# Expert sums moved from VectorE to ScalarE and GpSimd, a late softmax division, and a re-ordered middle

## The chip, the core and the metric

One core of one Trainium2 chip runs the whole program. The metric is device time in microseconds (us) of one launch; the median of 3 runs of the kernel before is 758.73 (755.66 to 761.65). The engines have one instruction stream each: PE (TensorE, matmul, with PEld its weight loads), DVE (VectorE), ACT (ScalarE), POOL (GpSimd) and SP (SyncE, which here only issues DMAs). An engine works strictly in the order of its stream and meets the others at semaphores.

## The reference, cut to what matters

The input x is [4, 256, 128] in float32; the kernel treats it as two halves of 512 tokens. Four blocks follow each other, each an attention and a feed-forward, both behind a layernorm and both added to x with a tanh gate:

```python
x = x + tanh(g_xattn[k]) * attention_k(layernorm(x), ctx, ctx)
x = x + tanh(g_ffn[k])   * feed_forward_k(layernorm(x))
```

What the change touches: attention 1 is a softmax over *heads* inside one token, so 16x16 scores of heads with 8 elements each; it needs no other token. Feed-forward 1 has six experts, two of them chosen for each token, and a shared one; feed-forward 2 has eight experts of width 256, two chosen. All experts are computed for all tokens and weighted:

```python
scores = einsum('bsqd,bskd->bsqk', qh, kh) / sqrt(hd)   # attention 1, causal over heads
out = einsum('bsqk,bskd->bsqd', softmax(scores), vh)
y = y + ge[:, e:e+1] * (silu(x @ w1[e]) * (x @ w3[e])) @ w2[e]   # feed-forwards 1 and 2, for each e
```

Attention 0 has relative positions, attention 2 is an mLSTM (gates, scans and a decay matrix), attention 3 is a retention with a norm per head, and the last feed-forward is four mixture layers in a row (moe0 to moe3).

## The kernel before, in words

Each half (hf = 0 or 1) runs through the chain att0, ffn0, att1, ffn1, att2, ffn2, att3, moe0 to moe3. Within a half these depend on each other, between halves nothing does: while one half is in a latency-bound attention, PE should have matmuls of the other. The text `ORDER` at the top of the kernel is the schedule: a list of steps such as `ffn1.0: y3` (part y3 of ffn1, half 0). Every engine walks the same list in its own function and issues its share of each step, so `ORDER` fixes all queues at once. `plan` walks the list too and deals out the eight PSUM banks in rings: "a" is drained by ACT, "d" by DVE, "s" and "o" are for outputs. From ffn1.1 up to moe0.1 ring "o" is the single bank 6. Before PE writes to a bank it waits until the previous use is drained.

The steps needed here:

- **att1.** With distance dl = query head minus key head, POOL multiplies XN by the context shifted by dl heads (step `x<dl>` or `scores`, L656, four buffers), DVE reduces each product to scores (`s<dl>`, L1441). Distances in `OWN_DISTANCES` are multiplied by DVE itself (L1435). Then DVE takes the maximum (L1763), subtracts it (L1764), ACT takes the exponential (L806), DVE sums (L1767), inverts (L1768) and multiplies all 1024 scores of each partition (L1769). Then for each distance DVE makes weighted values (`v<dl>` or `body1`, L1452, seven buffers), and PE adds them up through an identity matmul (function `weighted`). `body2` adds the sum to X (L1424), `tail` is the layernorm: DVE statistics, a power on POOL (L607), DVE again (L1336).
- **ffn0.** `head` makes masks, `body1` and `body2` the experts' first matmuls (`first`) and second ones (`then`), into one output bank.
- **ffn1, ffn2.** `hx` transposes the normed half (PE) and ACT copies it to XT; `hl` computes router logits; `t0` to `t3` are the choice of experts on DVE; `u<k>` is a gate and an up matmul (PE), Silu (ACT, L715) and their product (DVE, L1808); `y<e>` is the down matmul into bank 6 and its weighting: four DVE instructions, one for each 128 tokens, read the bank, multiply by the expert's weight and add into `acc` (L1823; L1816 copies the shared expert's). `last` adds `acc` to X, `n0` to `n3` are the layernorm.
- **att2.** `hg` gate matmuls, `flog` (ACT: Abs, Exp, Ln), `g0` to `g5` scans on DVE, `em` (ACT), `cols`, `rows<h>` (PE, ACT Exp with a table that Silu does not share, L839), `sc`, `val`, `out`, `mv`, `m0` to `m5`.
- **att3.** `k`, `hq` make rotated keys and queries on DVE, split in three bf16 parts, which SP restacks by DMA; `off`, `diag`, `ret`, `tok` are the retention; `rn0` to `rn7` the norm per head (DVE, with one ACT square root, L720, before rn6); `px`, `pl`, `p0` to `p6` the projection, residual and two norms.
- **moe.** `head`, `lg`, `wt` router; `h<e><c>` first matmuls with Gelu (ACT), `y<e>` second ones, `bias` seven POOL instructions and one on DVE.

## Time and profile before

| what | value |
|---|---|
| median of 3 runs | 758.73 us (755.66 to 761.65) |
| the profiled execution | 757.63 us, its span 755.8 us |
| PE busy | 657.6 us (87%), mean granted clock 0.923 |
| DVE busy | 473.8 us (63%) |
| ACT busy | 291.7 us (39%) |
| POOL busy | 132.0 us (17%) |

The span is what the profile records; the execution's own time is 1.8 us longer. A busy share is an average over stages: in the first 28 us and in parts of the middle PE is idle, elsewhere it never stops. The granted clock is the part of TensorE's full speed (2.4 GHz) that it was given; 0.5 is the lower level, 1.2 GHz.

### The profile page before, as it was taken

To read this page: it belongs to the slowest core of one execution; us is meant where nothing else is said; L and a number is where in the kernel's file an instruction comes from. 1 tells how busy PE (TensorE), PEld (TensorE's weight loads), DVE (VectorE), ACT (ScalarE), POOL (GpSimd) and SP (SyncE) were. 2 spreads that over 40 slices of the span, in tenths; PEclk is the share of its full clock that TensorE was granted. 3 is DMA by queue.
4 is the path that set the end of the run, shared out by engine and by line. 5 is a ranking of instruction groups with operands and counts; after the bars stand their busy time and mean duration, and the time that the engine had idled before them with its cause. 6 is when DMAs were issued, how large, how long until landed. Compare 5 with 4: busy or idle time off the path is not lost.

```text
span 755.8 us, 11941 instructions
## 1 busy us (share of the span) xinstructions
PE 657.6 (87%) x4626; PEld 461.7 (61%) x4626; DVE 473.8 (63%) x1362; ACT 291.7 (39%) x532; POOL 132.0 (17%) x145
## 2 busy tenths in 40 slices
PE   4589999899775798489999985797699999999997
PEld 2477767575643465355656663466477667767766
DVE  5357778418689656646686668635893585574632
ACT  1257767434032165233222321542442344343341
POOL 4300001005042100101000001400251043141510
PEclk9659999899978889889999997799699999999999
DMA  4630004130000000400011002200000300200000
GB/s 131 159 89 2 1 2 157 56 167 1 0 1 0 1 0 1 166 1 1 1 42 43 2 1 82 58 2 1 0 2 1 111 1 1 112 1 1 2 15 14
DMA packets 12008, 27.07 MB, mean 36 GB/s; under 512 B 816, under 2 KB 10288, under 8 KB 10800
## 3 DMA queue, kind: packets, MB, share of 16 engines
q1 hardware_dynamic: 11808, 26.17, 10.7%
q8 instruction: 37, 0.61, 0.3%
q10 hardware_dynamic: 144, 0.13, 0.1%
q14 instruction: 19, 0.16, 0.1%
HBM read 19.38 MB, written 0.52 MB: 26 GB/s over the span
## 4 chain that ended last, share of the span: by engine, by line
PE 74%; DVE 17%; ACT 3%; issue 2%; POOL 1%; DMA 1%; SPq 1%; DVEq 0%; ACTq 0%
PE bank L878 74%; DVE V L1336 3%; POOL RS L607 1%; DVE arena L1823 1%; DVE arena L1917 1%; DVE st L1329 1%; DVE W_scratch L1960 1%; DMA er<-W_scratch 1%; DVE base L1978 1%; ACT hidden L715 1%; ACT XT L715 1%; DMA X<-x_dram 0%; DVE X L1424 0%; SPq L527 0%; DVE XN L1637 0%
## 5 line engine op out<-in xcount | busy, mean ns | idle before, releaser
L715 ACT ACTIVATE hidden<-bank,small 128x512 f32<-128x512 f32 x154 | 105.6, 687 | 126.7 <-PE bank L878 126.6
L878 PE MATMUL bank<-arena 128*128 128x512 f32 (+1 forms) x288 | 123.9, 572 | 4.6 <-issue 2.7
L878 PEld LDWEIGHTS bank<-arena,hidden 128*128 128x128 f32 x1024 | 117.9, 192 | 10.4 <-issue 9.3
L878 PE MATMUL bank<-arena,hidden 128*128 128x128 f32 x1024 | 118.5, 275 | 0.0
L607 POOL TENSOR_TENSOR RS<-VE,mhalf 128x4 f32<-128x4 f32 (+1 forms) x20 | 24.0, 1199 | 512.8 <-DVE VE L1633 261.1
L878 PE MATMUL bank<-XT,W_scratch 128*128 128x512 f32 x200 | 99.6, 636 | 0.0
L1960 DVE SCALAR_TENSOR_TENSOR W_scratch<-bank,comb,W_scratch 128x128 f32<-128x128 f32 x128 | 36.0, 343 | 78.1 <-PE bank L878 77.8
L878 PEld LDWEIGHTS bank<-arena 128*128 128x128 f32 (+1 forms) x288 | 50.4, 187 | 56.2 <-issue 50.6
L878 PEld LDWEIGHTS bank<-W_scratch,hidden 128*128 128x128 f32 x560 | 66.6, 192 | 19.1 <-issue 11.8
L878 PE MATMUL bank<-W_scratch,hidden 128*128 128x128 f32 x560 | 69.3, 277 | 5.7 <-DVE hidden L1808 2.8
L878 PEld LDWEIGHTS bank<-XT,W_scratch 128*128 128x128 f32 x200 | 37.9, 204 | 37.9 <-issue 33.2
L715 ACT ACTIVATE gated<-bank 128x512 f32<-128x512 f32 x46 | 27.2, 596 | 69.9 <-PE bank L878 64.8
L1808 DVE TENSOR_TENSOR hidden<-bank,gated 128x512 f32<-128x512 f32 x46 | 31.4, 689 | 23.9 <-PE bank L878 15.8
L878 PE MATMUL bank<-small,hidden 128*128 128x128 f32 x256 | 37.8, 281 | 4.7 <-ACT hidden L715 1.6
L1823 DVE SCALAR_TENSOR_TENSOR arena<-bank,comb,arena 128x128 f32<-128x128 f32 x104 | 29.2, 343 | 13.6 <-PE bank L878 13.3
L878 PEld LDWEIGHTS bank<-small,hidden 128*128 128x128 f32 x256 | 27.4, 140 | 15.2 <-issue 11.8
L878 PE MATMUL bank<-q,er 49*128 49x32 bf16 (+1 forms) x512 | 22.2, 259 | 11.7 <-DMA er<-W_scratch 8.1
L764 ACT ACTIVATE hidden<-bank,negmax 128x128 f32<-128x128 f32 x64 | 23.6, 369 | 20.0 <-DVE negmax L1706 20.0
L765 ACT ACTIVATE hidden<-bank,negmax 128x256 f32<-128x256 f32 x64 | 30.5, 476 | 0.0
L1917 DVE TENSOR_SCALAR arena<-turned,small 128x512 f32<-128x512 f32 x32 | 24.8, 802 | 7.8 <-PE bank L878 6.0
L878 PEld LDWEIGHTS bank<-q,er 49*128 49x128 bf16 x512 | 21.7, 121 | 12.2 <-issue 12.2
L715 ACT ACTIVATE XT<-bank 128x512 f32<-128x512 f32 x12 | 7.2, 596 | 54.9 <-PE bank L878 54.9
(242 smaller groups left out, 982.4 us busy)
## 6 DMA issues: line engine op xcount, KB each, us to landing
arena<-w_dram SPq DMA_DIRECT2D x4, 2048.0 KB, 7.7
W_scratch<-w_dram SPq DMA_DIRECT2D x1, 3072.0 KB, 10.2
q<-hidden SPq DMA_DIRECT2D x12, 128.0 KB
W_scratch<-w_dram SPq DMA_DIRECT2D x1, 1536.0 KB, 6.7
k<-W_scratch SPq DMA_DIRECT2D x12, 128.0 KB
q<-W_scratch SPq DMA_DIRECT2D x12, 128.0 KB
W_scratch<-w_dram SPq DMA_DIRECT2D x1, 1344.0 KB, 9.5
small<-small_dram SPq DMA_DIRECT2D x1, 1319.5 KB, 15.5
```

Of the source, the lines that this page charges most:

```text
L607: pool.tensor_tensor(RS[:, 0:n], VE[:, 0:n], mhalf[:, 0:n], ALU.pow).then_inc(rstd_ready, 1)
L715: act.activation(dst, src, func, **kw).then_inc(act_drained, 1)
L764: act.activation(pr_[:, 0:P], BANK[turn.bank][:, 0:P], ACT.Exp, bias=negmax[:, n % 4, 0:1])
L765: act.activation(pr_[:, P:3 * P], BANK[turn.bank][:, P:3 * P], ACT.Exp, bias=negmax[:, n % 4, 1:2]).then_inc(score_drained, 1)
L878: return pe.matmul(dst, lhsT, rhs, start=start, stop=stop, is_transpose=turn or None, skip_group_check=True)
L1329: last = dve.bn_stats(st6[:, t, :], src[:, t, :])
L1336: last = dve.tensor_scalar(dst[:, t, :], src[:, t, :], mv[:, t, 0:1], RS[:, t:t + 1], ALU.subtract, ALU.mult)
L1808: dve.tensor_tensor(hidden[:, e % 2, c, :], b_, gated[:, k % 2, :], ALU.mult).then_inc(dve_drained, 1)
L1823: last = dve.scalar_tensor_tensor(acc[:, t, :], y[:, t, :], w, acc[:, t, :], ALU.mult, ALU.add)
L1917: dve.tensor_scalar(xe[e % 2], turned[:, hf, :], sm("lng")[:, k:k + 1], sm("lnb")[:, k:k + 1], ALU.mult, ALU.add).then_inc(xe_ready[hf], 1)
L1960: last = dve.scalar_tensor_tensor(znew[:, t, :], BANK[turn.bank][:, t * D:(t + 1) * D], comb[:, t * E3 + e:t * E3 + e + 1], znew[:, t, :], ...
L1978: settle(dve.tensor_tensor(base[hf][:, :, :], base[hf][:, :, :], bc(sm("g3b")[:, l * E3:(l + 1) * E3], [P, T, E3], 1), ALU.add))
```

## The change

1. **Experts of ffn1 and ffn2.** In `y<e>` ACT reads the bank and writes the weighted output: four Copy activations of 128x128 with a scale per token (one of 128x512 for the shared expert), into `acc` for the first expert and into one of two buffers for the others. POOL then adds the buffer to `acc`. DVE has nothing to do in `y<e>`; in `last` it waits for POOL's final add.
2. **att1.** The multiplication of all scores by the inverted sum is dropped; the output is multiplied by it instead (from PSUM into `own`), and a second instruction adds it to X. Half 0 now runs in `x` and `s` steps as half 1 did, and half 1 takes five distances on DVE, as half 0 did.
3. **ffn0.** `body2` is only `first` of the last expert; a new `body3` holds the second matmuls of two experts and the residual.
4. **ORDER** is another list from ffn0 to moe1.0. From moe1.0's last experts on it is the same.

The core of the diff:

```diff
-OWN_DISTANCES = (range(2, H, 3), ())
+OWN_DISTANCES = (range(2, H, 3), range(2, H, 3))
...
+    weighted_out = [hidden[:, 0, 2 + s, :].rearrange("p (t d) -> p t d", t=T) for s in range(2)]
...
@@ gpsimd
+                if name in ("ffn1", "ffn2") and part[0] == "y" and part != "y0":
+                    e = int(part[1:])
+                    pool.wait_ge(out_drained, turns[name, hf, "o", "y", e].drained)
+                    pool.tensor_tensor(acc, acc, weighted_out[e % 2], ALU.add).then_inc(part_added, 1)
+                    pool.wait_ge(part_added, seen(part_added))
...
@@ scalar
+                if name in ("ffn1", "ffn2") and part[0] == "y":
...
+                    if e >= 3:
+                        act.wait_ge(part_added, seen.last(part_added) - 2)
+                    act.wait_ge(out_filled, turn.filled)
+                    y = BANK[turn.bank].rearrange("p (t d) -> p t d", t=T)
+                    if g == E1 and name == "ffn1":
+                        last = act.activation(dst, y, ACT.Copy)
+                    else:
+                        for t in range(T):
+                            last = act.activation(dst[:, t, :], y[:, t, :], ACT.Copy,
+                                                  scale=combs[hf][:, t * R + g:t * R + g + 1])
+                    last.then_inc(out_drained, 1)
...
@@ tensor
                     if part == "body2":
                         pe.wait_ge(act_drained, at["a", "masked", 1].drained)
                         first(1, turned[:, 1, :])
+                    if part == "body3":
                         then(1)
                         then(2)
...
@@ vector
-                if part == "scores" and hf == 0 or part == "soft":
+                if part == "soft":
                     dve.wait_ge(expd1, seen(expd1))
                     settle(dve.tensor_reduce(mx, sc1, AX, ALU.add))
                     settle(dve.reciprocal(mx, mx))
-                    settle(dve.tensor_tensor(sc1, sc1, bc(mx, [P, T, H, H], 3), ALU.mult))
...
-                    residual(name, hf, BANK[turn.bank].rearrange("p (t d) -> p t d", t=T)).then_inc(score_drained, 1)
+                    dve.tensor_tensor(own[:, :, :].rearrange("p t (h e) -> p t h e", e=HD),
+                                      BANK[turn.bank].rearrange("p (t h e) -> p t h e", t=T, e=HD),
+                                      bc(mx, [P, T, H, HD], 3), ALU.mult).then_inc(score_drained, 1)
                     dve.wait_ge(score_drained, turn.drained)
+                    settle(residual(name, hf, own))
...
-                if name in ("ffn1", "ffn2") and part[0] == "y":
-                    e = int(part[1:])
-                    turn = at["o", "y", e]
-                    dve.wait_ge(out_filled, turn.filled)
...
-                                last = dve.scalar_tensor_tensor(acc[:, t, :], y[:, t, :], w, acc[:, t, :],
-                                                                ALU.mult, ALU.add)
-                    last.then_inc(out_drained, 1)
-                    dve.wait_ge(out_drained, turn.drained)
                 if name in ("ffn1", "ffn2") and part == "last":
-                    settle(residual(name, hf, acc))
+                    for e in range(1, E):
+                        seen(part_added)
+                    dve.wait_ge(part_added, seen.last(part_added))
+                    last = residual(name, hf, acc)
+                    last.then_inc(acc_taken, 1)
+                    dve.wait_ge(acc_taken, seen(acc_taken))
```

The places of the list that the prediction speaks of, before and after:

```diff
-ffn0.0: tail att1.0: scores ffn0.1: body2 att1.0: body1 body2 tail
-ffn1.0: hx ffn0.1: tail att1.1: x0 ffn1.0: hl t0 t1 ...
+ffn0.1: body2 ffn0.0: tail att1.0: x0 ... s15 scores soft v0 ... v15 body2 tail ffn0.1: body3 ffn1.0: hx hl
+t0 t1 u0 t2 u1 y0 ffn0.1: tail ffn1.0: u2 y1 att1.1: x0 x1 x3 s0 x4 ffn1.0: u3 y2 ...
-s12 s13 s14 ffn1.0: y4 u6 att1.1: s15 scores ffn1.0: y5 y6 att1.1: soft v0 v1 v2 v3 v4 ffn1.0: last n0 att1.1: v5
-ffn1.0: n1 att1.1: v6 ... v15 ffn1.0: n2 n3 att1.1: body2 tail att2.0: hx hg flog g0 g1 g3 ffn1.1: hx
+s12 s13 s14 s15 scores soft ffn1.0: y5 y6 att1.1: v0 v1 v2 v3 v4 ffn1.0: last n0 n1 n2 att1.1: v5 ...
+v11 ffn1.0: n3 att2.0: hx att1.1: v12 v13 v14 v15 body2 att2.0: hg flog att1.1: tail att2.0: g0 ffn1.1: hx hl t0 t1
-att2.0: m3 att2.1: g3 att2.0: m4 att2.1: g4 g5 em cols rows0 rows1 att2.0: m5 n0 n1 n2 n3 ffn2.0: hx att2.1: sc0g0
-sc1g0 rows2 val0g0 ffn2.0: hl t0 t1 att2.1: rows3 val1g0 sc0g1 sc1g1 out0 mv0 ... ffn2.0: u0 t2
+att2.1: cols rows0 att2.0: n2 n3 ffn2.0: hx att2.1: rows1 sc0g0 sc1g0 rows2 val0g0 ffn2.0: hl t0
+att2.1: rows3 val1g0 ffn2.0: t1 att2.1: sc0g1 ffn2.0: u0 att2.1: sc1g1 ...
-ffn2.1: y6 att3.0: ret6 ret7 tok3 rn0 ... rn7 ffn2.1: y7 last n0 n1 att3.0: px ffn2.1: n2
-att3.0: pl p0 ffn2.1: n3 att3.0: p1 p2 p3 p4 att3.1: hx k att3.0: p5 p6 att3.1: hq v hg moe0.0: head lg wt h00
+off7 diag14 diag15 ret6 ret7 tok3 rn0 rn1 rn2 rn3 rn4 ffn2.1: y6 att3.0: rn5 rn6 rn7 ffn2.1: y7 att3.0: px pl
+ffn2.1: last n0 n1 n2 n3 att3.1: hx att3.0: p0 p1 p2 att3.1: k att3.0: p3 p4 att3.1: hq v att3.0: p5 p6 moe0.0: head
+att3.1: hg gate moe0.0: lg att3.1: off0 diag0 diag1 off1 moe0.0: wt h00 ...
-moe0.0: tail att3.1: ret7 tok3 rn0 ... rn7 moe1.0: head lg att3.1: px pl p0 p1 p2 p3 p4 moe1.0: wt h00 ...
+att3.1: ... ret7 moe0.0: h33 att3.1: tok3 rn0 ... rn4 moe0.0: y2 att3.1: rn5 rn6 moe0.0: bias att3.1: rn7 moe0.0:
+y3 att3.1: px moe0.0: last tail moe1.0: head lg wt h00 h01 att3.1: pl p0 p1 p2 p3 p4 p5 moe1.0: h02 h03 att3.1: p6
```

## Rows read from the trace of the kernel before

**Rows 1.** Stretch, us, busy PE, PEld, DVE, ACT, POOL; granted clock, DMA share, GB/s.

```profile
220.00:240.00 20.00, 15.78 (x76) 10.04 (x76) 19.16 (x49) 4.53 (x7) 7.13 (x12) 0.99 0.00 1
240.00:260.00 20.00, 12.55 (x46) 7.93 (x47) 16.25 (x51) 1.39 (x2) 2.20 (x3) 0.75 0.00 0
340.00:360.00 20.00, 20.00 (x93) 11.80 (x90) 13.42 (x39) 6.71 (x11) 2.90 (x1) 1.00 0.00 1
481.00:482.00 1.00, 1.00 (x2) 0.34 (x1) 0.62 (x4) 0.85 (x2) 0.09 (x1) 0.50 0.09 20
500.00:550.00 50.00, 39.65 (x380) 28.31 (x379) 32.35 (x99) 19.29 (x29) 6.89 (x7) 0.86 0.00 1
```

**Rows 2.** Timeline of PE: start, us, work, in brackets the idle time before, its releaser.

```profile
188.11 7.08 PE L878 MATMUL bank<-W_scratch,hidden 128*128 128x128 f32 x62
...
197.15 2.65 PE L878 MATMUL bank<-arena,small 128*128 128x512 f32 x6 [1.73 <-DVE arena L1452]
...
209.58 0.69 PE L878 MATMUL bank<-small,XN 128*128 128x128 f32 x2 [4.60 <-DVE XN L1336]
...
245.87 4.66 PE L878 MATMUL bank<-arena,small 128*128 128x512 f32 x6 [7.50 <-DVE arena L1452]
...
257.94 1.08 PE L878 MATMUL bank<-CT,small 128*64 128x256 f32 x4 [0.69 <-ACT XT L715]
...
265.03 1.88 PE L878 MATMUL bank<-small,XT 128*128 128x6 f32 x8 [2.92 <-ACT XT L715]
...
323.77 2.90 PE L878 MATMUL bank<-W_scratch,small 128*128 128x512 f32 x4 [0.87 <-ACT W_scratch L839]
...
338.33 0.92 PE L878 MATMUL bank<-XT,CT 32*128 32x256 f32 x8 [0.83 <-DVE W_scratch L1851]
...
456.05 1.12 PE L878 MATMUL bank<-small,arena 128*128 128x128 f32 x4 [4.71 <-DVE arena L1569]
...
534.21 1.87 PE L878 MATMUL bank<-small,turned 128*128 128x4 f32 x8 [4.18 <-ACT turned L715]
```

**Rows 3.** The chain of waits: the whole run of value steps of att1.0.

```profile
197.15 7.84 PE bank L878 x32
```

**Rows 4.** Timeline of DVE: start, us, work.

```profile
192.12 1.23 DVE L1769 TENSOR_TENSOR arena<-arena,sums 128x1024 f32<-128x1024 f32 x1
...
213.29 0.18 DVE L1793 TENSOR_TENSOR lg<-bank,small 128x24 f32<-128x24 f32 x1
...
214.62 1.25 DVE L1374 TENSOR_TENSOR rt<-lg 128x144 f32<-128x144 f32 x1
...
218.16 0.31 DVE L1379 TENSOR_TENSOR rt<-rt 128x144 f32<-128x144 f32 x1
...
245.03 1.79 DVE L1452 TENSOR_TENSOR arena<-CX,arena 128x512 f32<-128x512 f32 x3
```

**Rows 5.** Groups of instructions by line: busy us, mean ns of one, idle before.

```profile
L1823 DVE SCALAR_TENSOR_TENSOR arena<-bank,comb,arena 128x128 f32<-128x128 f32 x104 | 29.2, 343 | 13.6 <-PE bank L878 13.3
L1435 DVE TENSOR_TENSOR W_scratch<-XN,CX 128x448 f32<-128x448 f32 (+4 forms) x5 | 2.7, 543 | 0.0
L683 POOL TENSOR_TENSOR CX<-CX,W_scratch 128x512 f32<-128x512 f32 x16 | 20.5, 1281 | 1.3
```

**Rows 6.** Timeline: ACT in a decay step and at moe0.0's h00; SP's restack DMAs.

```profile
281.42 1.35 ACT L839 ACTIVATE W_scratch<-bank,a_tok 128x256 f32<-128x256 f32 x4
...
482.66 2.59 ACT L715 ACTIVATE hidden<-bank,small 128x512 f32<-128x512 f32 x4
...
474.59 3.86 SPq L527 DMA_DIRECT2D q<-W_scratch  x6
```

**Rows 7.** Timeline of DVE: both ends of the retention norm of att3.0, and p6 of att3.1.

```profile
449.27 0.69 DVE L1543 TENSOR_REDUCE arena<-W_scratch 128x64 f32<-128x512 f32 x1
...
455.30 0.69 DVE L1569 TENSOR_TENSOR arena<-W_scratch 128x512 f32<-128x512 f32 x1
...
546.11 4.55 DVE L1601 TENSOR_SCALAR XN<-X,mv,RS 128x128 f32<-128x128 f32 x4
```

More of the change, by code:

```diff
@@ L87 @@
-h02 h03 h10 h11 xe2 h12 att3.1: gate off0 diag0 diag1 off1 diag2 moe0.0: h13 zc xe3 y0 h20 h21 att3.1: diag3 moe0.0:
-h22 att3.1: ret0 off2 diag4 diag5 moe0.0: h23 y1 h30 att3.1: ret1 moe0.0: h31 h32 h33 att3.1: tok0 off3 diag6 diag7
-ret2 moe0.0: y2 bias att3.1: off4 diag8 diag9 ret3 tok1 off5 diag10 diag11 ret4 off6 diag12 moe0.0: y3 last att3.1:
-diag13 ret5 tok2 off7 diag14 diag15 ret6 moe0.0: tail att3.1: ret7 tok3 rn0 rn1 rn2 rn3 rn4 rn5 rn6 rn7 moe1.0: head
-lg att3.1: px pl p0 p1 p2 p3 p4 moe1.0: wt h00 h01 h02 h03 h10 h11 att3.1: p5 moe1.0: h12 att3.1: p6 moe1.0: h13
@@ new lines @@
+att3.1: hg gate moe0.0: lg att3.1: off0 diag0 diag1 off1 moe0.0: wt h00 h01 h02 h03 h10 h11 xe2 h12 h13 zc xe3 y0
+h20 att3.1: diag2 diag3 ret0 off2 diag4 diag5 ret1 moe0.0: h21 att3.1: tok0 off3 diag6 diag7 ret2 moe0.0: h22 h23 y1
+att3.1: off4 moe0.0: h30 h31 att3.1: diag8 diag9 ret3 moe0.0: h32 att3.1: tok1 off5 diag10 diag11 ret4 off6 diag12
+diag13 ret5 tok2 off7 diag14 diag15 ret6 ret7 moe0.0: h33 att3.1: tok3 rn0 rn1 rn2 rn3 rn4 moe0.0: y2 att3.1: rn5
+rn6 moe0.0: bias att3.1: rn7 moe0.0: y3 att3.1: px moe0.0: last tail moe1.0: head lg wt h00 h01 att3.1: pl p0 p1 p2
@@ L102 @@
+y3 last
 """
```

116 lines of the change are left out of this document (59 added, 57 removed).

## The prediction

> **What bounds the kernel now.** I read the stretches first, then PE's timeline for its gaps, then DVE's for what ends them. From 340 us for a hundred microseconds PE never stops (20.00 busy of 20.00) [rows 1]; what the change takes off DVE there is worth nothing. At 220 to 240 it is DVE that is full, 19.16 of 20, and PE idles; from 500 to 550 PE has 39.65 of 50, behind one serial chain. PE's gaps that a change of the middle can touch are listed [rows 2]: 1.73 and 4.60 us around att1.0, 7.50 before the values of att1.1, 2.92 before the logits of ffn1.1, 0.87 and 0.83 in att2.1, 4.71 after the retention norm of att3.0, 4.18 in that of att3.1. A gap costs twice: after one of 7.50 us the first six value matmuls took 4.66 us, after one of 1.73 us 2.65 [rows 2], and the mean granted clock of 240 to 260 is 0.75, of 500 to 550 0.86 [rows 1]: PE came back at the lower of its two levels (0.5, or 1.2 GHz). So I go through the order gap by gap. All times are those of the profiled execution, 757.63 us with a span of 755.8; the median of the three runs is 1.1 us above it.
>
> **Prices.** Experts: 104 DVE instructions are 29.2 us [rows 5], 1.12 for each four, and go. ACT has no such instruction; the nearest are four activations from PSUM with a scalar per partition in 1.35 us, two of them twice as wide, which is the upper end, and 0.65 for one of 128x512 (four in 2.59) [rows 6], the lower end for the same data in four pieces. I take 1.15, near the row with four in a series. POOL's addition is that of 1281 ns [rows 5]. Between 340 and 360 ACT is busy 6.71 of 20 and POOL 2.90 [rows 1]; three to four experts fall in 20 us of ffn2, 4 more for ACT and 5 for POOL: neither becomes the bound. Multiplying 1024 scores, 1.23 us [rows 4], is replaced by two 128x512 instructions where one stood, so +0.7: a gain of 0.5 for each half. Half 1's five own products are +2.7 on DVE [rows 5], POOL's share of them goes.
>
> **att1.0 to the start of ffn1.0.** Without then(1) and then(2) PE has nothing after 188.1. DVE can begin the values at 192.12, where the multiplication stood [rows 4], so PE starts at 192.85 instead of 197.15: 4.3 earlier, after a gap of 4.7 instead of 1.73. The value run took 7.84 [rows 3]; after such a gap I add 2.0 (4.66 less 2.65) and end at 202.7. Then body3, 7.3 us (62 of its 64 matmuls are 7.08 [rows 2]), to 210.0. The layernorm of att1.0, 4.60 us of idle PE before, is fully under it. hx of ffn1.0 comes at 210.0 against 209.58: **+0.4**, but at full clock.
>
> **ffn1.0 with att1.1.** Before, DVE worked from the logits (213.29) to the first value (245.03) [rows 4] without pause worth naming, 31.7 us. Now: less seven experts (24 of those 1.12/4 instructions, 6.7, and a copy of 0.7), less 1.2 for the multiplication, less 2.8 because att1.1's products no longer run beside the expert choice (three instructions at about 1.25 instead of 0.31 [rows 4]), plus 2.7 own products, plus 3.8 for the layernorm of ffn0.1 (4.60 less the residual), which used to lie in the 4.60 gap. That is 26.8, and I allow 1.5 for waits on Silu and on POOL's first product. Logits come at 212.5 (full clock), so the first value at 240.8: **-4.2**. Bank 6 costs here: y5's copy stands behind the exponential in ACT's queue, so y6 ends at 241.8 and PE's values begin then, again at the low level: 9.8 us and a transpose in their midst, gate matmuls of att2.0 at 253.0 against 257.94 [rows 2]. After these (2.8 us) DVE takes the gates, 0.5, then the tail of att1.1, 3.8; hx, ACT's copy, logits of ffn1.1 at 262.4 against 265.03: **-2.7**. POOL's last addition (ACT 1.15, POOL 1.28 after y6) ends near 244.3, as the fifth value is done; 0.6 of DVE wait, hidden by PE's value run.
>
> **ffn1.1 to ffn2.0.** PE-bound both times with the same work; a new gap of 1.9 us at sc1g0 (it follows sc0g0 directly after ACT's decay step, 1.35 us [rows 6]) replaces two of 1.2 and 0.8. So -2.7 stands up to the `cols` of att2.1, whose scan chain and its idle PE stay. Then hx stands in the 0.87 wait for ACT and u0 of ffn2.0 in the 0.83 wait for DVE [rows 2]: **-1.7** more. -4.4 at 340 us, carried through the saturated stretch.
>
> **att3.0 to moe0.0.** y6 moves behind tok3: the retention norm starts 2.0 earlier (449.27 before [rows 7]), but ACT's weighting of y6 and a table load of 1.28 stand before the square root, 0.8 back: px 1.3 earlier. DVE's y7 (1.12) is gone. `last` and the norm now precede p0, but run while px and pl do: the transposes of att3.1 come 2.5 earlier. I follow DVE: k from 461.3, hq from 466.5 to 471.0, p6 to 473.4, router logits to 478.2. The keys and queries are restacked by SP: before, its six DMAs began at 474.59 [rows 6] and the traffic was over by about 481.3, 6.7 later (DMA share 0.09 in that microsecond [rows 1]); now off0 stands before h00 and waits for them, until 475.8, which is in time. ACT begins h00 at 479.7 against 482.66 [rows 6], **-3.0**, with 1.5 us of matmuls of att3.1 already done: **-1.5**.
>
> **moe0.0, att3.1, moe1.0.** The norm chain of att3.1 (6.4 us from tok3 if it is like att3.0's, 449.27 to 456.0 [rows 7]) goes under y2 and y3, 3.6 us each: the 4.18 gap and 0.8 at tok3 go. In turn the tail of moe0.0 stands free: accumulate 1.13, layernorm 3.8, a gap of 4.4 and then low clock until about h01, and near 1 us before moe0.1's head. Before, 500 to 550 has 10.35 us of idle PE [rows 1], and I put the low clock (mean 0.86) at 4.2 more than full speed would need: 14.5. By my count now: 0.8 at tok2, 0.4 at ret7, 4.4, 0.7 for ACT's copy, 0.9 and 0.7 at moe0.1's head, 4.5 of low clock, 12.4: **-2.1**.
>
> **Sum:** -2.7 -1.7 -3.0 -1.5 -2.1 = -11.0. Against it stands POOL beside DVE. An instruction of 0.31 took 1.25 while POOL multiplied [rows 4], and four of att3.1's p6 4.55 (the same four take 1.11 elsewhere) beside the bias work [rows 7]. But beside saturated POOL, att1.0's five own products took 2.7 in all [rows 5], 0.3 each above a straight line. Eight additions fall on DVE's critical stretches (six in ffn1.0, two in the norm of att3.0): between 0 and 8 x 1.28; I take 0.3 each, nearest the row of like operations, 2.4. That leaves -8.6, so 749.0 in the profiled execution's terms; I name **749** and leave the 1.1 us of the median to the range.
>
> **Rivals.**
> *A, the lead is lost at hand-overs, and DVE is relieved where nothing waits for it* (chance 0.24): 755 to 760. Each `last` now ends ACT 1.15 + POOL 1.28 after the matmul instead of 1.12, four times 1.3 = 5.2, and the moved gaps of att1.0 and moe0.0 are as long as those they replace. By this -11.0 shrinks by 5.2 and by the 4.1 of the two reordered gaps, -1.7 or 756. For it: every gap I close reappears elsewhere, 4.60 as 4.7. Against: at three of the four `last` steps other work covers.
> *B, the lock* (0.12): slower. A DVE instruction with two inputs in SBUF waits for the whole of POOL's. 28 additions of 1.28 are 36 us; from 0.4 us each on the path the 11.0 are gone, at 0.64 (half an addition) it is 757.6 - 11.0 + 18 = 765. The place is ffn1.0 and the scans of att2. Against it: most of the 28 run under saturated PE. The Trainium skill (SBUF — State Buffer, Who interferes with whom) states this rule: the pair of ports is an exclusive lock, and the loser blocks for the full instruction. By it 1.25 for 0.31 [rows 4] is what one expects, and the trace agrees.
> *C, more than I count* (0.14): 740 to 745, if the gap before att1.0's values does not lower the clock (2.0) and additions cost nothing (2.4).
> Otherwise the forecast, 745 to 754 (0.50).
>
> **Numbers.** Range 741 to 761: the forecast, C without its lowest end, A whole, and of B the mildest part. About 1% can be told from no change, so the borders are 751.1 and 766.3 against the median of 758.73: faster 0.58 (C and seven eighths of the forecast), same 0.33 (the rest, A and mild B), slower 0.09.
>
> **What would show it.** PE idle before att1.0's values 4.7 us and no gap before ffn1.0's hx; first value of att1.1 about 4 us earlier; DVE in 220 to 240 still near full without L1823; about 1.15 us for four Copies and 1.28 for an addition; PE full from 340 to 440; the 4.71 gap after tok3 near 2.6; a new gap of 4.4 after moe0.0's y3 in place of 4.18. I am wrong if ACT, in queue order, holds Silu behind a y step long enough that PE waits, if POOL's additions pile up until ACT waits for its two buffers, or if DVE's scans and norms grow beside POOL.

## The result, and the profile after

The changed kernel took 763.2 us (median of 8 runs, 760.88 to 764.67), the kernel before 758.9 beside it: a ratio of 1.006, 95% interval 1.0037 to 1.0082. It is 0.6% slower, where I had forecast 749 us and a range up to 761; within 1% I had put at 0.33. The profiled execution took 762.59 us, its span is 760.8 (before: 757.63 and 755.8).

Two executions can differ by up to 4 us before any changed instruction runs: the same run of 32 down matmuls of ffn0 began at 180.92 in the kernel before and at 180.39 in the changed one, and in the runs below between 179.15 (e2) and 183.11 (e10). So positions from single traces are compared from such a common point, and verdicts come from the timed ratios. Between the kernel before and the changed one the point differs by 0.5 us. I give the leads between these two as they stand; counted from the point each lead is 0.5 less and each loss 0.5 more.

The page of the changed kernel: busy time, then line, engine, work and count, busy us and mean ns, idle before and its releaser.

```profile
PE 656.9 (86%) x4626; PEld 460.7 (61%) x4626; DVE 447.4 (59%) x1253; ACT 317.5 (42%) x642; POOL 163.2 (21%) x166
...
L677 POOL TENSOR_TENSOR arena<-arena,hidden 128x512 f32<-128x512 f32 x26 | 33.7, 1294 | 108.0 <-ACT hidden L853 107.9
L1843 DVE TENSOR_TENSOR hidden<-bank,gated 128x512 f32<-128x512 f32 x46 | 31.4, 689 | 42.8 <-ACT gated L726 27.5
L853 ACT ACTIVATE hidden<-bank,comb 128x128 f32<-128x128 f32 x104 | 29.6, 370 | 38.7 <-PE bank L916 36.7
```

DVE lost 26 us of work, ACT gained 26 and POOL 31, and PE's is what it was. The prices of single operations were right. What changed is who waits. The stretches of the changed kernel, columns as in [rows 1]:

```profile
220.00:240.00 20.00, 12.25 (x56) 7.03 (x54) 17.20 (x33) 8.64 (x23) 14.14 (x15) 0.89 0.00 1
...
340.00:360.00 20.00, 20.00 (x99) 12.14 (x98) 11.85 (x31) 7.78 (x21) 4.13 (x2) 1.00 0.00 1
...
460.00:490.00 30.00, 18.42 (x68) 11.97 (x69) 21.11 (x64) 8.76 (x13) 6.63 (x7) 0.70 0.32 88
500.00:550.00 50.00, 41.78 (x380) 29.57 (x369) 28.25 (x93) 19.32 (x29) 1.49 (x2) 0.90 0.00 1
```

From 500 to 550 PE works 2.1 us more than before [rows 1]; but from 460 to 490, a stretch that I had followed on DVE only, it works 18.42 where the kernel before has 21.87:

```profile
460.00:490.00 30.00, 21.87 (x86) 12.93 (x87) 22.73 (x66) 11.31 (x16) 10.17 (x10) 0.75 0.29 88
```

PE's timeline of the changed kernel at the places of [rows 2]:

```profile
192.44 5.14 PE L916 MATMUL bank<-arena,small 128*128 128x512 f32 x6 [4.69 <-DVE arena L1490]
...
210.03 0.60 PE L916 MATMUL bank<-small,XN 128*128 128x128 f32 x4
...
243.14 5.14 PE L916 MATMUL bank<-arena,small 128*128 128x512 f32 x6 [8.12 <-DVE arena L1490]
...
254.28 1.08 PE L916 MATMUL bank<-CT,small 128*64 128x256 f32 x4
...
263.73 1.87 PE L916 MATMUL bank<-small,XT 128*128 128x6 f32 x8 [0.69 <-ACT XT L726]
...
338.19 0.92 PE L916 MATMUL bank<-XT,CT 32*128 32x256 f32 x8
...
456.51 0.66 PE L916 MATMUL bank<-small,arena 128*128 128x128 f32 x4 [3.57 <-DVE arena L1607]
...
474.89 1.11 PE L916 MATMUL bank<-small,V 128*128 128x128 f32 x4 [7.35 <-DVE V L1639]
...
481.96 1.86 PE L916 MATMUL bank<-q,k 48*128 48x128 bf16 x16 [3.14 <-issue]
...
537.32 1.11 PE L916 MATMUL bank<-small,V 128*128 128x128 f32 x4 [4.22 <-DVE V L1373]
...
569.90 3.84 PE L916 MATMUL bank<-arena,hidden 128*128 128x128 f32 x32 [1.64 <-DVE W_scratch L1982]
```

Against the kernel before the lead is 2.7 us at the first value of att1.1 (245.87), 3.7 at the gate matmuls of att2.0 (257.94), 1.3 at the logits of ffn1.1 (265.03), 1.4 at y7 of ffn2.0 (386.14 against 384.75). At px of att3.0 it is gone (456.05 against 456.51). The head of moe0.0 is 4.2 late (470.69 before), its h00 3.2, the router of moe0.1 2.8, the end 5.0.

### The profile page after: what moved, and what is told of

It reads as the page before. It is cut to its first block and busy times, and to the rows that moved or that the text cites. A ratio compares the mean times of both kernels' runs of the same rounds, so it can differ in the third digit from the quotient of the medians.

```text
span 760.8 us, 12008 instructions
## 1 busy us (share of the span) xinstructions
PE 656.9 (86%) x4626; PEld 460.7 (61%) x4626; DVE 447.4 (59%) x1253; ACT 317.5 (42%) x642; POOL 163.2 (21%) x166
## 5 line engine op out<-in xcount | busy, mean ns | idle before, releaser
L916 PE MATMUL bank<-XT,W_scratch 128*128 128x512 f32 x200 | 97.0, 620 | 0.0
L677 POOL TENSOR_TENSOR arena<-arena,hidden 128x512 f32<-128x512 f32 x26 | 33.7, 1294 | 108.0 <-ACT hidden L853 107.9
L853 ACT ACTIVATE hidden<-bank,comb 128x128 f32<-128x128 f32 x104 | 29.6, 370 | 38.7 <-PE bank L916 36.7
```

Of the source, the lines that this page charges most:

```text
L677: pool.tensor_tensor(acc, acc, weighted_out[e % 2], ALU.add).then_inc(part_added, 1)
L853: last = act.activation(dst[:, t, :], y[:, t, :], ACT.Copy, scale=combs[hf][:, t * R + g:t * R + g + 1])
L916: return pe.matmul(dst, lhsT, rhs, start=start, stop=stop, is_transpose=turn or None, skip_group_check=True)
```

## The experiments

Times are medians; ratios are to the kernel before on the same chip, with their 95% intervals. A difference between two ratios is known to some 0.3% (2.3 us).

| run | what it is | us | ratio |
|---|---|---|---|
| | changed kernel | 763.2 | 1.0060 (1.0037 to 1.0082) |
| e1 | changed, weighting back on DVE | 770.05 | 1.0140 (1.0112 to 1.0169) |
| e2 | before, with the weighting alone | 765.23 | 1.0077 (1.0051 to 1.0103) |
| e3 | changed, old order behind y7 of ffn2.0 | 760.3 | 1.0013 (0.9991 to 1.0035) |
| e4 | e3, weighting back on DVE | 765.55 | 1.0093 (1.0062 to 1.0123) |
| e5 | before, with the late division alone | 757.86 | 0.9991 (0.9966 to 1.0017) |
| e6 | changed, additions on DVE | 768.49 | 1.0119 (1.0086 to 1.0152) |
| e7 | changed, two spots of the late order undone | 760.01 | 1.0009 (0.9985 to 1.0033) |
| e8 | before, ffn1.0 alone weighted by ACT and POOL | 756.5 | 0.9965 (0.9944 to 0.9985) |
| e9 | e7, weighting in ffn1.0 and ffn2.0 only | 760.3 | 1.0016 (0.9996 to 1.0037) |
| e10 | e8 and the late division | 756.95 | 0.9975 (0.9955 to 0.9995) |
| e11 | changed, a second idle addition behind each | 772.52 | 1.0188 (1.0163 to 1.0212) |
| e12 | e7, weighting in ffn1.0 only | 763.62 | 1.0076 (1.0051 to 1.0100) |
| e13 | e7, two named waits cleared | 761.25 | 1.0029 (1.0010 to 1.0048) |
| e14 | e7, weighting not in ffn2.1 | 762.27 | 1.0040 (1.0023 to 1.0058) |
| e15 | e8, two additions later | 756.27 | 0.9973 (0.9958 to 0.9988) |
| e16 | before, with 26 idle additions | 758.75 | 1.0000 (0.9980 to 1.0019) |
| e17 | before, ffn1.1 alone weighted by ACT and POOL | 765.1 | 1.0090 (1.0063 to 1.0117) |
| e18 | before, ffn2.0 alone weighted by ACT and POOL | 760.55 | 1.0026 (1.0007 to 1.0044) |

### Which part costs: e1 to e4

My theory was that the new order of the last third costs the time; the rivals, that the weighting costs it, or that the new order needs DVE relieved. The edit of e1 and e4 (and, the other way round, of e2):

```diff
-                            last = act.activation(dst[:, t, :], y[:, t, :], ACT.Copy, scale=...)
-                    pool.tensor_tensor(acc, acc, weighted_out[e % 2], ALU.add).then_inc(part_added, 1)
+                                last = dve.scalar_tensor_tensor(acc[:, t, :], y[:, t, :], w, acc[:, t, :],
+                                                                ALU.mult, ALU.add)
```

> The changed kernel with its first part undone: VectorE weights and sums the expert outputs of ffn1 and ffn2 again, ScalarE and GpSimd do not; the new order, the late division and the own distances of half 1 stay. Theory 1 (the new order of the last third costs the time): by the trace of the changed kernel the lead over the kernel before is 1.4 us at y7 of ffn2.0 (384.75 against 386.14) and turns into a loss of 5.0 us at the end, which is a cost of about 6.4 us behind that point, and most of it stands in att3.1 and moe0, where no expert of ffn is weighted. Then this kernel is about as slow as the changed one: 761 to 765 us, ratio to the kernel before 1.003 to 1.009. Theory 2 (the weighting in two more engines costs it, by hand-overs and by VectorE slowed beside GpSimd's 26 additions of 1.29 us): this kernel is faster than the changed one by 3 to 6 us, 757 to 760 us. Theory 3 (the new order needs VectorE free, which the weighting had given it): slower than the changed kernel, 766 us or more.

> The kernel before with the first part alone: ScalarE weights, GpSimd adds; order, division and distances as before. Theory 1 (the late order costs, the weighting by itself does not): 755 to 760 us, and the head of moe0.0 is not later than 470.7. Theory 2 (the weighting costs by hand-overs and by the neighbours GpSimd and VectorE): 762 us or more, with PE idle in front of matmuls that wait on ScalarE's hidden or gate values in ffn1.1, ffn2.0 and ffn2.1, and VectorE waiting on GpSimd at each last.

The edit of e3 is to the list alone: of its 378 steps from `ffn2.0: y7` on, each as the kernel before has them.

> The changed kernel in which the 378 steps from y7 of ffn2.0 on stand in the order of the kernel before; all else as changed. Theory 1 (late order): the 6.4 us lost behind y7 come back in most part, 756 to 759 us, ratio 0.996 to 1.000, and moe0.0's head starts its matmul before 471. Theory 2 (weighting in ScalarE and GpSimd): the loss remains, 761 us or more, since ffn2.1 still weighs its eight outputs there.

> The order of the run before it (new up to y7 of ffn2.0, that of the kernel before behind it) and the first part undone as well, so that what is left of the change is the early order, the late division and the own distances of half 1. Theory 1 (late order alone costs): 756 to 760 us, within 2 us of the run before it. Theory 2 (weighting costs): 2 to 5 us faster than the run before it, 752 to 757 us. Theory 3 (the early order rests on the weighting being gone from VectorE): slower than the run before it by 2 us or more.

All three theories held in part, and the parts do not add up. The weighting alone costs 0.77% in the old order and is worth 0.80% in the new one (1.0140 less 1.0060; e4 less e3 says the same, 0.80). The new order, without the weighting for which it makes room, costs 1.4%; e1 keeps the late division and half 1's own distances too, and of these only the division was run by itself (e5). The late list costs 0.47% of that (the changed kernel less e3). Where the new order needs DVE free is seen on PE in e1:

```profile
247.66 2.84 PE L880 MATMUL bank<-arena,small 128*128 128x512 f32 x3 [9.30 <-DVE arena L1454]
...
287.44 1.16 PE L880 MATMUL bank<-W_scratch,hidden 128*128 128x128 f32 x8 [2.06 <-DVE arena L1822]
...
361.70 2.05 PE L880 MATMUL bank<-W_scratch,hidden 128*128 128x128 f32 x16 [1.97 <-DVE arena L1822]
...
371.34 0.86 PE L880 MATMUL bank<-small,XN 128*128 128x128 f32 x4 [2.37 <-DVE XN L1639]
```

The first value of att1.1 comes 4.5 us later than in the changed kernel (8.12 us of idle PE there, 9.30 here), and in ffn1.1 and ffn2.0 PE waits for L1822, DVE's weighting, with the one output bank in its hand.

### The late order: e7

```diff
-... ffn2.1: last n0 n1 n2 n3 att3.1: hx att3.0: p0 p1 p2 att3.1: k att3.0: p3 p4 att3.1: hq v att3.0: p5 p6
-moe0.0: head att3.1: hg gate moe0.0: lg att3.1: off0 diag0 diag1 off1 moe0.0: wt h00 ... h12 h13
+... ffn2.1: last n0 n1 n2 n3 att3.0: p0 p1 p2 p3 p4 att3.1: hx k att3.0: p5 p6 moe0.0: head
+att3.1: hq v hg moe0.0: lg wt h00 ... h12 att3.1: gate off0 diag0 diag1 off1 moe0.0: h13
```

> The changed kernel with two spots of its order as they are in the kernel before: hx and k of att3.1 behind p4 of att3.0 and hq and v behind the head of moe0.0; gate, off0, diag0, diag1 and off1 of att3.1 behind h12 of moe0.0. Theory 1 (the late loss is local: VectorE's k and hq work ahead of p5 makes the head of moe0.0 4.2 us late, and off0 holds h00 behind the transfer of q): the head of moe0.0 starts at 470 to 472, h00 on ScalarE near 482, and the time is 759 to 761 us, all that the run with the whole old order behind y7 gave back. Theory 2 (the loss is spread over the late order): at most 1 us faster than the changed kernel, 762 to 764 us, with the lead at h00 gone again by the tail of moe0.0.

Theory 1 holds in the time: 0.51% back, as much as e3 gave back with all 378 steps. Two things stood here. DVE made k and hq of att3.1 ahead of p5, and PE waited 7.35 us for the norm (474.89 above). And off0 of att3.1 stood ahead of h00, waiting for q. SyncE's timeline in the changed kernel:

```profile
466.95 3.87 SPq L532 DMA_DIRECT2D k<-W_scratch  x6
471.93 3.86 SPq L532 DMA_DIRECT2D q<-W_scratch  x6
```

The matmul that reads q began at 481.96, 10.0 us after the first of its six transfers was issued (the DMA share is 0.10 in the microsecond from 480, 0.02 in the next, then nothing). I had taken 6.7 from the kernel before, where they are issued at 474.59 [rows 6]; here k's six had been issued only 5 us ahead. ACT in the changed kernel shows what this does to h00:

```profile
482.58 0.60 ACT L726 ACTIVATE arena<-bank 128x512 f32<-128x512 f32 x1 [3.42 <-PE bank L916]
...
484.35 0.21 ACT L742 ACTIVATE pr<-lg 128x16 f32<-128x16 f32 x1
...
485.87 0.69 ACT L726 ACTIVATE hidden<-bank,small 128x512 f32<-128x512 f32 x1
```

DVE had the router's logits ready for the exponential (L742) at 481.93, but in ACT's queue it stands behind the copies of what off0 and diag0 leave in their banks, and runs at 484.35, 2.4 us later. In the kernel before it followed the logits within 0.03 us (481.13). With 0.8 us by which the logits themselves are late (478.94 against 478.12) this is the whole 3.2 at h00. In e7:

```profile
471.62 1.11 PE L914 MATMUL bank<-small,V 128*128 128x128 f32 x4 [4.99 <-DVE V L1637]
...
486.06 4.11 PE L914 MATMUL bank<-arena 128*128 128x512 f32 x5 [4.42 <-ACT hidden L724]
```

471.62 in an execution that ran 1.75 us behind the other at 180: 5.0 earlier. Part of it goes into the new wait for ACT's Gelu of h00, which starts at 485.32: 2.3 earlier, and not near 482 as expected.

### The price of the weighting, feed-forward by feed-forward: e8, e17, e18, e9, e12, e14

One edit with different lists; in a feed-forward that is not in it DVE weights and adds as before:

```diff
+OFFLOADED = (('ffn1', 0),)
-                if name in ("ffn1", "ffn2") and part[0] == "y":
+                if (name, hf) in OFFLOADED and part[0] == "y":
```

> The kernel before with the weighting on ScalarE and GpSimd in ffn1.0 alone; ffn1.1, ffn2.0 and ffn2.1 on VectorE, order, division and distances as before. Theory 1 (the weighting pays where VectorE ends the waits, beside att1.1, and costs where ScalarE is the busy one, as in ffn1.1 beside att2.0 where the run with the weighting everywhere lost 4.4 us between 281 and 297): the gain of 1.3 us at the first value matmul of att1.1 is kept, 756 to 758.5 us. Theory 2 (it costs in every stage): 759 us or more.

> The kernel before with the weighting on ScalarE and GpSimd in ffn1.1 alone. Theory queue (beside att2.0 ScalarE changes its table at every turn between Exp and Silu, and a weighting of 1.16 us ahead of each turn makes hidden and the one output bank late): PE stalls of 1.0 and 2.7 us in front of matmuls that wait for ScalarE's weighting, as in e2 at 281.5 and 295.8, and 762 to 764 us, 4 to 5 us over the kernel before. Theory 2 (e2 lost there only since ffn1.0 had run ahead; a wait further on takes it back): within 1 us of the kernel before.

> The kernel before with the weighting on ScalarE and GpSimd in ffn2.0 alone. Theory 1 (e2's trace from 330 to 348 shows its price, 3 us): 761 to 763 us. Theory 2 (the new order's gain of 3.3 us from this same weighting, e12 against e7, holds here too, since VectorE is freed): 755 to 758 us.

In the old order: ffn1.0 gains 0.35%, ffn1.1 costs 0.90%, ffn2.0 costs 0.26%, sum +0.81; all four together (e2) +0.77. If the parts add up, ffn2.1 is about nothing, give or take 0.5; it was not run by itself, so that they add up is not shown. For e18 the trace's 3 us were right in sign, 2.0 in size. What ffn1.1 pays is ACT's queue. ACT in e17, in the stretch ahead of PE's longest wait, and that wait:

```profile
292.65 1.16 ACT L853 ACTIVATE hidden<-bank,comb 128x128 f32<-128x128 f32 x4
293.83 1.28 ACT L726 ACT_TABLE_LOAD   x1
295.12 0.60 ACT L726 ACTIVATE gated<-bank 128x512 f32<-128x512 f32 x1
296.35 1.28 ACT L877 ACT_TABLE_LOAD   x1 [0.63 <-PE bank L916]
297.65 1.35 ACT L877 ACTIVATE arena<-bank,a_tok 128x256 f32<-128x256 f32 x4
298.88 1.16 ACT L853 ACTIVATE hidden<-bank,comb 128x128 f32<-128x128 f32 x4
```

```profile
285.77 1.16 PE L916 MATMUL bank<-W_scratch,hidden 128*128 128x128 f32 x8 [1.03 <-ACT hidden L853]
...
300.09 2.08 PE L916 MATMUL bank<-W_scratch,hidden 128*128 128x128 f32 x8 [2.75 <-ACT hidden L853]
302.09 1.50 PE L916 MATMUL bank<-W_scratch,V 128*33 128x256 f32 x8
```

ACT changes its table for every Silu and every decay row, 1.28 us each; the weighting of y5 stands behind such a pair and drains the only output bank 2.75 us after PE wants it for y6. DVE, which did it before, was free (the kernel before waits 1.22 there). ACT is busy 42% of the changed kernel's span; in e17 it is busy 8.92 us of the ten from 282 and 7.36 of the next ten.

The two waits are 2.6 us more than the kernel before has, and the loss is larger, because PE comes back at the lower clock. The eight matmuls behind the wait of 2.75 take 2.08, those of 285.77 took 1.16; the next eight take 1.50, and 0.84 in the kernel before (at 296.42). The stretch of e17 behind the wait, columns as in [rows 1]:

```profile
302.00:304.00 2.00, 2.00 (x10) 1.04 (x10) 0.00 (x0) 1.14 (x4) 0.46 (x1) 0.50 0.00 0
```

The granted clock is 0.50 there, and 1.00 from 297 to 299 in the kernel before. From the common point at 180, e17 is 2.6 us late when this wait ends, and 5.6 late at 309.15 (301.42 before), with no further wait of PE between the two: 3.0 us are the clock's.

The Trainium skill (ScalarE: Activation LUTs, What ACT_TABLE_LOAD costs) gives some 1283 ns for the load and some 1380 ns more for a drain. The trace agrees with the first and shows nothing of the second: the row after each load starts 0.01 to 0.02 us behind its end, and the load of 293.83 starts 0.02 us behind the row ahead of it.

> The run e7 (changed kernel, head of att3.1 and off0 late again, 760.0 us) with the weighting left on ScalarE and GpSimd in ffn1.0 and ffn2.0 only; ffn1.1 and ffn2.1 back on VectorE. From the traces of the changed kernel against the run with the weighting undone everywhere: undone, its distance behind the changed kernel shrinks from 4.5 us at the first value matmul of att1.1 to 1.1 us at 350, so in ffn1.1 beside att2 the weighting costs about 3.4; and from 7.5 us at 394 to 6.0 at 457, so in ffn2.1 it costs about 1.5. Theory 1 (stages are priced by themselves): 760.0 - 4.9 = 755 us, 754 to 757. Theory 2 (the order is fitted to the weighting being off VectorE): 760 us or more.

> The run e7 with the weighting on ScalarE and GpSimd in ffn1.0 only; the other three on VectorE. Undone everywhere, the distance behind the changed kernel grew from 1.1 us at 350 to 6.2 at the last outputs of ffn2.0, so its weighting there is worth about 5. Theory 1 (stages by themselves): 5 us over the run with ffn1.0 and ffn2.0, near 760 us. Theory 2 (ffn2.0's share is swallowed by the saturated stretch): within 1 us of it.

> The run e7 with the weighting undone in ffn2.1 alone. Theory 1 (ffn2.1's weighting costs 1.3 to 1.5 us at px of att3.0, by the table load behind the weighting of y6 and by the addition of y7): px no later than 1 us after the end of the variance path, 758 to 759.5 us against 760.0 of e7. Theory 2 (VectorE, freed there, gains as much as ScalarE's queue costs): 760 to 761 us.

In the new order, by differences of ratios: ffn2.0's weighting is worth 0.60% (e12 less e9), where in the old order it cost 0.26. For ffn1.1 (+0.24%, e14 less e9) and ffn2.1 (-0.31%, e7 less e14) the differences are about as large as their uncertainty; e9 did not give the 5 us that I had read off two traces, nor e14 its 1.3. (e9 has no trace that can be read; only its time is used.) Prices read from the distance between two traces held roughly in the old order, and not in the new.

### ScalarE's queue or the shared port: e6, e11, e16

```diff
-                    pool.tensor_tensor(acc, acc, weighted_out[e % 2], ALU.add).then_inc(part_added, 1)
+                    dve.tensor_tensor(acc, acc, weighted_out[e % 2], ALU.add).then_inc(part_added, 1)
```

> The changed kernel with GpSimd's 26 additions given to VectorE; ScalarE still weights, order as changed. Theory lock (an operation of VectorE whose operands all lie in SBUF waits until GpSimd's running addition ends, as the four rows of the changed kernel at 233.92, 241.95, 356.03 and 454.82 show with 0.8, 1.4, 1.0 and 0.9 us over their lone length): those four are back at their lone length, and the time is 758 to 761 us, faster than the changed kernel by 2 to 5 us. Theory queue (what costs is ScalarE's weighting between its Silu and Exp work, while GpSimd is a free helper): the additions of 0.7 us each, 18 us in all, weigh on VectorE, and the time is 764 to 768 us.

```diff
                     pool.wait_ge(part_added, seen(part_added))
+                    settle(pool.tensor_tensor(idle_sum[:, :], idle_sum[:, :], idle_sum[:, :], ALU.add))
```

> The changed kernel in which GpSimd follows each of its 26 weighting additions by a second one of 128x512 elements in a buffer of its own that nothing reads. Nobody waits for the second ones except GpSimd's own next work (and so a following addition or inverse root). Theory lock (VectorE is held up while GpSimd adds): the held-up time of 4.1 us in the changed kernel about doubles, 766 to 768 us, and more rows of VectorE with all operands in SBUF stand above their lone length in the feed-forward stages. Theory queue: GpSimd is idle 79 % of the time there and VectorE mostly reads a bank or waits, so at most 1.5 us more, 763 to 765 us.

```diff
+                if name in ("ffn1", "ffn2") and part[0] == "y" and part != "y0":
+                    pool.wait_ge(out_drained, turns[name, hf, "o", "y", int(part[1:])].drained)
+                    settle(pool.tensor_tensor(idle_sum[:, :], idle_sum[:, :], idle_sum[:, :], ALU.add))
```

> The kernel before with GpSimd making, behind each output of ffn1 and ffn2 but the first, an addition of 128x512 elements in a buffer of its own that nothing reads: 26 of 1.27 us, started when VectorE has weighted that output. ScalarE and VectorE do what they did. Theory lock: VectorE is held up in those of its operations that have all operands in SBUF, and the time is 763 to 767 us, most of the 7 us that the weighting costs in this order. Theory queue (the price in this order is ScalarE's): 759 to 761 us.

The port is shared, as four instructions of DVE and their neighbours on POOL show in the changed kernel (first DVE, then POOL):

```profile
241.95 3.22 DVE L1490 TENSOR_TENSOR arena<-CX,arena 128x512 f32<-128x512 f32 x3
...
356.03 1.67 DVE L1560 TENSOR_TENSOR arena<-arena,RS 128x512 f32<-128x512 f32 x1 [3.00 <-POOL RS L612]
...
454.82 1.63 DVE L1607 TENSOR_TENSOR arena<-W_scratch 128x512 f32<-128x512 f32 x1
...
564.06 4.63 DVE L1972 SCALAR_TENSOR_TENSOR W_scratch<-W_scratch,csum,CX 128x128 f32<-128x128 f32 x4
```

```profile
241.19 2.93 POOL L677 TENSOR_TENSOR arena<-arena,hidden 128x512 f32<-128x512 f32 x2 [5.66 <-ACT hidden L853]
...
355.89 1.26 POOL L677 TENSOR_TENSOR arena<-arena,hidden 128x512 f32<-128x512 f32 x1
...
454.32 1.58 POOL L677 TENSOR_TENSOR arena<-arena,hidden 128x512 f32<-128x512 f32 x1 [2.08 <-ACT hidden L853]
...
563.96 1.05 POOL L686 TENSOR_TENSOR CX<-comb,W_scratch 128x512 f32<-128x512 f32 x1 [4.00 <-DVE comb L1456]
```

Alone these DVE rows take 1.79 (three, [rows 4]), 0.69, 0.69 [rows 7] and 1.13 (the kernel before, at 557.56). Each begins beside a POOL instruction and ends at most its lone length after it; L1972's four meet several. Summed over the rows of DVE in the feed-forwards that lie beside one of the 26 additions, against the usual length of the same form, DVE is held up 4.1 us. 13 products of a bank with `gated` that ran beside an addition took 0.68 to 0.69 us, as alone. The Trainium skill (SBUF — State Buffer, Who interferes with whom) says just this: only an instruction of VectorE with two inputs in SBUF, or in a mode that uses both ports, meets GpSimd, and then the one that comes later blocks until the other is through.

But is the port the price? e6 takes POOL away and is 0.59% slower than the changed kernel: 26 additions on DVE, 18 us, cost more than the lock. e16 puts 26 idle additions (28.7 us of POOL) into the old order, and they cost nothing, 1.0000: they start when DVE has just finished weighting and mostly find it waiting or reading a bank. That makes e16 a weak test: only one row of DVE grows beside them, by 0.7 us (1.15 for 0.42, at 387.70), so it shows that additions placed there are free, and not that the lock is. e11 does the same to the changed kernel and costs 1.28%, 9.7 us. DVE in e11:

```profile
246.24 4.06 DVE L1493 TENSOR_TENSOR arena<-CX,arena 128x512 f32<-128x512 f32 x3
...
461.43 1.64 DVE L1610 TENSOR_TENSOR arena<-W_scratch 128x512 f32<-128x512 f32 x1
462.99 1.52 DVE L1464 SCALAR_TENSOR_TENSOR X<-arena,TG,X 128x512 f32<-128x512 f32 x1
```

The held-up time in the feed-forwards grows from 4.1 to 12.8 us. That is close to the 9.7, but the second additions also stand in POOL's queue ahead of products, powers and real additions, so how the 9.7 divides between port and queue stays open. For the old order the traces of e17 and e2 say more than e16. In e17, which costs 0.90%, no row of DVE beside the six additions is longer than alone: that price is ACT's queue and the clock behind it, not the port. In e2 such rows grow by 2.7 us in all, 1.4 of them in ffn1.0, whose weighting gains time.

### Clearing the waits that the trace names: e13, e15, and the late division: e5, e10

```diff
+                    if (name, hf, e) == ("ffn1", 0, 5):
+                        pool.wait_ge(av1_ready, H + 3)
...
-rn4 ffn2.1: y6 att3.0: rn5 rn6 rn7
+rn4 rn5 ffn2.1: y6 att3.0: rn6 rn7
```

> The run e7 with two more changes: GpSimd holds the additions of y5 and y6 of ffn1.0 until VectorE has made the first three value products of att1.1, and y6 of ffn2.1 stands behind rn5 of att3.0 (ScalarE's square root), not ahead of it. Theory 1 (both places are on the path): the three products at 242 take 1.8 us and not 3.2, the first value matmul of att1.1 comes 0.8 to 1.4 us earlier, ScalarE's table load is done before the variance is ready, px of att3.0 comes 1.3 us earlier, and the time is 757 to 758.5 us against 760.0 of e7. Theory 2 (other waits take their place: the last of ffn1.0, the last of ffn2.1): 759 to 761 us.

The second line is for this, on ACT in the changed kernel:

```profile
449.69 1.14 ACT L853 ACTIVATE hidden<-bank,comb 128x128 f32<-128x128 f32 x4 [3.37 <-PE bank L916]
450.86 1.28 ACT L731 ACT_TABLE_LOAD   x1
452.15 0.26 ACT L731 ACTIVATE arena<-arena 128x64 f32<-128x64 f32 x1
```

In the kernel before ACT loads the table at 448.02, while the square root still waits for the variance until 452.6. Here the weighting of y6 stands between, and the load is on the path. e13 clears both places, and PE shows the waits that take over:

```profile
242.79 5.14 PE L916 MATMUL bank<-arena,small 128*128 128x512 f32 x6 [7.77 <-DVE arena L1490]
...
452.07 2.05 PE L916 MATMUL bank<-W_scratch,hidden 128*128 128x128 f32 x16 [2.62 <-ACT hidden L853]
455.25 0.66 PE L916 MATMUL bank<-small,arena 128*128 128x128 f32 x4 [1.12 <-DVE arena L1607]
...
461.52 1.12 PE L916 MATMUL bank<-small,XN 128*128 128x128 f32 x4 [3.34 <-DVE XN L1675]
```

px waits 1.12 instead of 3.57, but y7 waits 2.62 for the weighting of y6, and the next half's hx 3.34 instead of 1.16. The three value products take 1.79 us again, and the first value comes only 0.35 earlier: the lock held mostly the second and third, which PE did not want yet. Theory 2: 1.0029 against 1.0009, nothing gained.

e15 makes the first of these two changes in e8; e5 and e10 divide late in the kernel before and in e8:

```diff
-                    settle(dve.tensor_tensor(sc1, sc1, bc(mx, [P, T, H, H], 3), ALU.mult))
...
-                    residual(name, hf, BANK[turn.bank].rearrange(...)).then_inc(score_drained, 1)
+                    dve.tensor_tensor(own..., BANK[turn.bank]..., bc(mx, [P, T, H, HD], 3), ALU.mult).then_inc(score_drained, 1)
+                    settle(residual(name, hf, own))
```

> The run e8 (the kernel before with ffn1.0 weighted on ScalarE and GpSimd, 756.5 us) in which GpSimd holds the additions of y5 and y6 until the first three value products of att1.1 are made. In e8 VectorE stands 0.4 us over its lone length in the division at 241.15 and 0.95 in the products at 242.82. Theory lock: the first value matmul 0.9 to 1.4 us earlier, 755 to 756 us. Theory 2 (the last of ffn1.0, now waited for, is what ffn1.1's head needs): 756 to 757.5 us.

> The kernel before with one part of the change alone: the distance softmax is not divided before its use, the heads' sums are divided behind the output matmul. Theory 1 (parts are priced by themselves): VectorE loses a division of 128x1024 elements ahead of the first value product of each half and gains one of 128x512 behind it, so the first value matmul of att1.0 (197.15) and of att1.1 (245.87) come about 1 us earlier each, and the time is 755.5 to 758.5 us. Theory 2 (the order around it is fitted to the old length and swallows it): within 1 us of the kernel before.

> The kernel before with the late division and with the weighting of ffn1.0 alone on ScalarE and GpSimd. Theory 1 (the two add up): 0.9991 x 0.9965 = 0.9956 of the kernel before, 755.5 us, 754 to 757. Theory 2 (both shorten the same wait, the one ahead of att1.1's first value, and the second gains nothing): as the run with ffn1.0 alone, 756 to 758 us.

None is told from its base (0.9973 against 0.9965, 0.9991 against 1, 0.9975 against 0.9965). e15 does start its first value 1.0 us earlier than e8 and has lost it within 8 us. The fastest version found, from which e10 and e15 are not told, is e8, the kernel before with one feed-forward of four weighted elsewhere: 0.35% faster than before, 0.95% than the changed one.

## Why the prediction was wrong

Right: the prices (four Copies 1.14, forecast 1.15; additions 1.29, forecast 1.28); the first value of att1.0 (192.44, forecast 192.85, after 4.69 us of idle PE, 4.7), half-speed values behind it, hx of ffn1.0 at 210.03 (210.0); PE full from 340 to 360; a new gap of 4.22 behind moe0.0 (4.4); and 2.1 us more work for PE in 500 to 550, though of that only 0.4 came to the router of moe0.1, 3.2 late at h00 and 2.8 there.

The terms of the sum stand on top of each other, so the places it forecasts are 4.4 us early at y7 of ffn2.0, 5.7 at px of att3.0, 7.4 at h00 and 11.0 at the end, less 2.4 for the additions. Measured are 1.4 early, 0.5 late, 3.2 late, 5.0 late. Of the 13.6 us between forecast and result 3.0 are lost up to y7, 7.6 from there to h00, 5.4 behind it, less the 2.4 that the sum had set aside.

**att3.0 to h00 of moe0.0, -3.0: it was +4.6 (1.4 early to 3.2 late).** This is the step that failed most, 7.6 of the 13.6 us. I followed DVE through the right sequence, k, hq, p6, router logits, in places counted without the 4.4 us of lead that the sum adds. They came at 463.95 (forecast 461.3), 469.31 (466.5), 475.87 (473.4, the end of p6) and 478.94 (478.2): 0.7 to 2.8 late even so, and the logits 5.1 late with the lead in place. That 478.2 lies near 478.94 is luck. Then I let q arrive by 475.8, "which is in time", from a time of 6.7 us that holds where the other restack had been issued 6.9 us ahead. Its transfers began 2.8 us later than that needs and took 10.0: it was there at 481.96, and held the router's exponential for 2.4 us in ACT's queue. And I never set the head of moe0.0 against its old place: it is 4.2 us late, with DVE's k and hq in front. e7 shows the two to be worth 3.9 us, known to some 2.3, and no rival had them.

**att1.1, -4.2: it was -2.7.** The chain on DVE took longer than the 1.5 us I allowed. POOL's addition of y1 stood ahead of the product of distance 0 (DVE waited 1.08 until 223.79), and two own products were held up, one by a product of POOL, one by an addition (1.16 and 1.11 us for what took 0.52 and 0.34 in att1.0). The 0.3 for each addition in the sum was meant for this; one hand-over and two locks made it 2.5 us in one stretch. And the sum took off the weighting of y5 and y6 in full, which before lay in DVE's wait for ACT's exponential (239.62 to 241.91); without it DVE waits there for 1.12.

**The logits of ffn1.1, -2.7, and att2.1, -1.7 more: -1.3, and 0.8 more, of which 0.5 was gone by y7.** The logits miss only what the gate matmuls missed (254.28, forecast 253.0). In att2.1 the step worked in part. u0 fills the gap of 0.83: at 338.19 PE does not wait. Of the gap of 0.87 hx takes 0.34 (0.53 left, at 323.18). The lead grows from 1.1 at `cols` (316.67 against 317.77) to 1.9 at y0 of ffn2.0 (346.75 against 348.60), and is 1.4 at y7.

**px of att3.0, -1.3: it was +1.9 (1.4 early to 0.5 late).** The retention norm of att3.0 began 1.7 earlier than before (447.53 against 449.27), but 1.4 of that is the lead: y6 behind tok3 gave 0.3 in place of 2.0. I charged 0.8 for the weighting and the table load; the square root came 1.3 late by them, and 0.9 came from the addition of y7 beside L1607. e13 shows that even without them nothing is won.

**The rest, -1.5 and -2.1: it was +1.8.** The 4.63 us of L1972 beside moe0.1's bias work (PE idle for 1.64 at 569.90) were nowhere in my sum. The new list has `wt` of moe0.1 ahead of `bias` of moe1.0, so POOL's next seven instructions start at 563.96, just ahead of DVE's L1972; before, that row ran at 557.56, with POOL idle. The loss is 2.8 at the router of moe0.1 and 4.6 at 569.90 (565.28 before), of 5.0 at the end. No run puts `wt` back, so that this one step costs the 1.8 is read from the trace and not shown.

Of the rivals, A (lost at hand-overs) comes nearest in kind and stopped at 760; it named the `last` steps, while the runs in the old order show ACT's queue in ffn1.1 (e17), which I had dismissed by a count over ffn2, 6.71 busy of 20. B had the sign, and its lock exists, but not at its size: 4.1 us of DVE time in place of 18. It also counts 28 additions where there are 26, and the norm chain put at 6.4 us is 6.7 by its own two rows; neither enters the sum. The deeper fault is one of method: I added the parts, each against the old order. The weighting is +0.77% in one order and -0.80% in the other.

What stays open: why e7, with the early lead and both late spots mended, is not faster than the kernel before, so that most of the forecast gain is accounted for by positions in single traces alone; how e11's 9.7 us divide; ffn1.1's and ffn2.1's price in the new order; and what half 1's own distances and ffn0's `body3` do by themselves, for which there is no run.

## What to carry to other kernels

Before moving work to an engine that is idle on average, read its queue in the stretch where the work would stand: with a table change of 1.28 us at every turn ScalarE was nearly full in the one place where it held the only output bank, and this cost 0.9%, about half of it because PE came back from the wait at the lower clock; the same move one feed-forward earlier gained 0.35%. Try such a move stage by stage, and keep the stages that pay. When an order and an assignment of work change together, price neither against the other's old partner; and of a step moved earlier, ask first who was behind it in the queue and which transfers now run beside its own.
